# Turning the softmax maxima into rows: TensorE transposes and one transfer instead of VectorE transposes and four

### What does this kernel compute?

```python
query = seq2 + b_self
q = (query @ Wq + bq).reshape(b, l2, H, DH).transpose(0, 2, 1, 3)
k = (key @ Wk + bk).reshape(b, l1 + l2, H, DH).transpose(0, 2, 1, 3)
v = (value @ Wv + bv).reshape(b, l1 + l2, H, DH).transpose(0, 2, 1, 3)
score_prev = jnp.einsum('bhqd,bhkd->bhqk', q, k[:, :, :l1]) * SCALE
score_self = (q * k[:, :, l1:]).sum(-1, keepdims=True) * SCALE
score_prev = jnp.where(mask[:, None, None, :], score_prev, -jnp.inf)
weights = jax.nn.softmax(jnp.concatenate([score_prev, score_self], -1), axis=-1)
attn = jnp.einsum('bhqk,bhkd->bhqd', weights[..., :-1], v[:, :, :l1])
attn = attn + weights[..., -1:] * v[:, :, l1:]
x = x + attn.transpose(0, 2, 1, 3).reshape(b, l2, H * DH) @ Wo + bo
...
x = x + layernorm(x + relu(x @ w1 + b1) @ w2 + b2) * gamma + beta    # w1, w2, ... chosen per batch
x = x + (x @ W[subject].T + bias)                                    # chosen per batch
x = x + pooled(x)        # 256 x 256 masked softmax of one score a token, times x
```

### What was edited?

The DVE transposes, their tiles `mT` and the four transfers per half go. In their place TensorE transposes the maxima of one half against the identity, once per block of 128 queries (two for each half, four a step), into bank `M[0]`, partitions 0 to 7; ScalarE copies the 8 x 256 result into a new tile `mrow`, and one transfer takes it to `qst`. `mneg` now has a layout of (block, head). Half 0 of batch t+1 is turned after `scores(5)`, ahead of the first weighted sum of step t, and half 1 of batch t after `scores(0)` and the second weighted sum of the step before. The waits on the transfers change with their number.

```diff
 PIECES = [
-    (0, "pv1", -1, 3), (1, "ks", 1, 2), (1, "h", -2, 1), (2, "num0", -1, 0),
+    (0, "pv1", -1, 3), (0, "m1", 0, 0), (1, "ks", 1, 2), (1, "h", -2, 1), (2, "num0", -1, 0),
     (2, "num1", -1, 1), (2, "q", 2, 3), (3, "srep", -3, 2), (3, "ad", -2, 0), (3, "k", 2, 1),
-    (4, "ss", 1, 2), (4, "v", 1, 0), (5, "pT", -3, 1), (5, "aT", -1, 2), 
+    (4, "ss", 1, 2), (4, "v", 1, 0), (5, "pT", -3, 1), (5, "aT", -1, 2), (5, "m0", 1, 0),
     (5, "pv0", 0, 3), (6, "x2T", -2, 1), (6, "pool", -3, 0), (6, "wo", -1, 3), (7, "vs", 1, 2),
...
         mx = [sb(f"mx{i}", [P, 2, H]) for i in range(2)]
-        mneg = [sb(f"mneg{i}", [P, 2 * H], F32R) for i in range(2)]
-        mnegc = [a[:, :].rearrange("p (h c) -> p c h", c=2) for a in mneg]
-        mT = [sb(f"mT{i}", [P, P // 4]) for i in range(2)]
+        mneg = [sb(f"mneg{i}", [P, 2, H], F32R) for i in range(2)]
+        mrow = sb("mrow", [PAIRS, 2, P], F32R)
         earg = sb("earg", [P, 2, H])
...
-            def maxima_put(half, b, par):
-
-                pairs = slice(PH * half, PH * half + PH)
-                sp.wait_ge(sem(f"mT{half}"), done(b))
-                for a in range(4):
-                    rows = slice(32 * a + H * half, 32 * a + H * half + H)
-                    sp.dma_start(qst[par][MROW:P:64, pairs, :].rearrange("e p (c a j) -> e p c a j", c=2, a=4)[:, :, :, a, :].bitcast(F32),
-                                 mT[half][rows, :]).then_inc(sem(f"mput{half}"), 16)
-
             def fold_load(j):
...
                 if on["C"]:
-                    maxima_put(1, t, par)
+                    sp.wait_ge(sem("mrow1"), done(t))
+                    sp.dma_start(qst[par][MROW:P:64, PH:PAIRS, :].bitcast(F32), mrow[:, :, :].bitcast(F32)).then_inc(sem("mput1"), 16)
                 if on["G"]:
...
                 if on["B"]:
-                    maxima_put(0, t + 1, odd)
+                    sp.wait_ge(sem("mrow0"), done(t + 1))
+                    sp.dma_start(qst[odd][MROW:P:64, 0:PH, :].bitcast(F32), mrow[:, :, :].bitcast(F32)).then_inc(sem("mput0"), 16)
                 if isinstance(t, int) and t == 0:
...
             READER = {"q": (("qf", 1, 1),), "k": (("kf", 1, 1),), "ks": (("prod", 1, 1),), "v": (("v", 1, 1),),
-                      "vs": (("vself", 1, 1),), "ss": (("nself", 1, 1),), "num0": (("nv", 2, 1),), "num1": (("nv", 2, 2),),
+                      "vs": (("vself", 1, 1),), "ss": (("nself", 1, 1),), "m0": (("mrow0", 1, 1),),
+                      "m1": (("mrow1", 1, 1),), "num0": (("nv", 2, 1),), "num1": (("nv", 2, 2),),
                       "aT": (("aTlo", 1, 1),), "wo": (("x1", 1, 1),), "x1T": (("x1Tlo", 1, 1), ("x1bT", 1, 1)),
...
                     if on["C"] and pair % PH == 0:
-                        pe.wait_ge(sem(f"mput{pair // PH}"), done(t, 64))
+                        pe.wait_ge(sem(f"mput{pair // PH}"), done(t, 16))
                     if on["B"] and pair % PH == 0:
...
+                def rows_of_maxima(half, b, i):
+                    free(f"m{half}")
+                    pe.wait_ge(sem(f"mneg{half}"), done(b))
+                    for c in range(2):
+                        last = nc.tensor.transpose(bank[f"m{half}"][0:8, c * P:c * P + P],
+                                                   mneg[i][:, c, 8 * half:8 * half + 8].bitcast(F32), ident[:])
+                    last.then_inc(sem(f"m{half}_pe"), 1)
+
                 def project(name, w, src):
...
                     scores(4)
+                    rows_of_maxima(0, t + 1, odd)
                     scores(5)
...
                     weighted(1, t - 1, odd)
+                if on["C"]:
+                    rows_of_maxima(1, t, par)
                 scores(1)
...
                     turn(bank["aT"], att).then_inc(sem("aT_pe"), 1)
+                if on["B"]:
+                    rows_of_maxima(0, t + 1, odd)
                 if on["C"]:
...
                     copy(vself[:], halves("vs")).then_inc(sem("vself"), 1)
+
+                def maxima_out(half, b):
+
+                    act.wait_ge(sem(f"m{half}_pe"), done(b))
+                    act.wait_ge(sem(f"mput{1 - half}"), done(b - 1 + half, 16))
+                    copy(mrow[:], bank[f"m{half}"][0:PAIRS, 0:S].rearrange("p (c q) -> p c q", c=2)).then_inc(sem(f"mrow{half}"), 1)
...
                     values_out()
+                    maxima_out(0, 0)
                     own_values_out()
...
                     own_high()
+                if on["C"]:
+                    maxima_out(1, t)
                 if on["G"]:
...
                     copy(aT[0][:], halves("aT")).then_inc(sem("aThi"), 1)
+                if on["B"]:
+                    maxima_out(0, t + 1)
                 if on["F"]:
...
                 nc.vector.memset(vaug[i][:, :, :, DH:DH + 1], 1.0).then_inc(sem("vaug_set"), 1)
-            for i in range(2):
-                nc.vector.memset(mneg[i][:].bitcast(F32), 0.0).then_inc(sem("mneg_set"), 1)
-            dve.wait_ge(sem("mneg_set"), 2)
             after(nc.vector.memset(rec[:], 0.0))
...
                     dve.wait_ge(sem("maxed"), before(b, 8 * half + 8))
-                    nc.vector.scalar_tensor_tensor(out=mnegc[i][:, :, hs], in0=mx[i][:, :, hs], scalar=-1.0,
-                                                          in1=nself[i][:, :, hs], op0=ALU.mult,
-                                                   op1=ALU.min).then_inc(sem(f"mneg{half}"), 1)
-
-                def maxima_turn(half, b, i):
-
-                    dve.wait_ge(sem(f"mneg{half}"), done(b))
-                    dve.wait_ge(sem(f"mput{half}"), done(b - 1, 64))
-                    nc.vector.transpose(mT[half][:], mneg[i][:].bitcast(F32)).then_inc(sem(f"mT{half}"), 1)
+                    dve.wait_ge(sem(f"m{half}_pe"), done(b - 2))
+                    return nc.vector.scalar_tensor_tensor(out=mneg[i][:, :, hs], in0=mx[i][:, :, hs], scalar=-1.0,
+                                                          in1=nself[i][:, :, hs], op0=ALU.mult, op1=ALU.min)
...
                     own_negated()
-                    maxima(0, t + 1, odd)
-                    maxima_turn(0, t + 1, odd)
+                    maxima(0, t + 1, odd).then_inc(sem("mneg0"), 1)
                     for u in range(8, UNITS):
                         unit(u)
-                    maxima(1, t + 1, odd)
-                    maxima_turn(1, t + 1, odd)
+                    maxima(1, t + 1, odd).then_inc(sem("mneg1"), 1)
                     output_bias()
                     return
                 if on["C"]:
                     dve.wait_ge(sem("mneg1"), done(t))
                     dve.wait_ge(sem("mneg0"), done(t))
                     dve.wait_ge(sem("eself"), done(t - 1))
-                    nc.vector.tensor_tensor(earg[:], mnegc[par].bitcast(F32), nself[par][:],
+                    nc.vector.tensor_tensor(earg[:], mneg[par][:].bitcast(F32), nself[par][:],
                                             ALU.subtract).then_inc(sem("earg"), 1)
...
                 if on["B"]:
-                    maxima(0, t + 1, odd)
+                    maxima(0, t + 1, odd).then_inc(sem("mneg0"), 1)
                 if on["F"]:
...
                     nc.vector.bn_aggr(mv[:, 1, :], st[:, 1, :]).then_inc(sem("var"), 1)
-                if on["B"]:
-                    maxima_turn(0, t + 1, odd)
                 unit(10)
...
                 if on["B"]:
-                    maxima(1, t + 1, odd)
+                    maxima(1, t + 1, odd).then_inc(sem("mneg1"), 1)
                 if on["F"]:
                     third(0, t - 2)
-                if on["B"]:
-                    maxima_turn(1, t + 1, odd)
                 if on["E"]:
```

### What does the profiler show before the change?

One profiled execution on the slowest core, in us unless ns is written; L12 is line 12 of the kernel. 1 busy time (PEld: TensorE's weight loads), 2 busy tenths in 40 slices (PEclk: granted clock), 3 DMA queues, 4 the chain that ended last, 5 costly groups with the idle time before them and its releaser, 6 DMA issues. The chain is left out here.

```text
span 956.9 us, 27946 instructions
## 1 busy us (share of the span) xinstructions
PE 915.0 (96%) x8564; PEld 764.2 (80%) x8564; DVE 695.3 (73%) x1608; ACT 641.1 (67%) x1377; POOL 608.0 (64%) x771
## 2 busy tenths in 40 slices
PE   8899999999999999999999999999999999999855
PEld 7787788888888888888888888888888888877544
DVE  7765777877777778777777777777777777776442
ACT  2355677777677777776777777767777776677541
POOL 5333777767666777666676766666777676655551
PEclk9999999999999999999999999999999999999876
DMA  5544335344433444444334444443353444432311
GB/s 199 173 138 142 114 110 158 128 147 156 132 126 114 143 142 139 146 145 134 117 122 148 138 133 156 139 130 122 119 156 126 145 156 135 122 108 74 96 43 34
DMA packets 113193, 124.55 MB, mean 130 GB/s; under 512 B 23525, under 2 KB 95094, under 8 KB 113142
## 3 DMA queue, kind: packets, MB, share of 16 engines
q1 hardware_dynamic: 111846, 122.44, 40.5%
q10 hardware_dynamic: 1296, 1.46, 0.5%
HBM read 64.05 MB, written 8.96 MB: 76 GB/s over the span
## 5 line engine op out<-in xcount | busy, mean ns | idle before, releaser
L1132 DVE TENSOR_REDUCE mx<-SN 128x2 f32<-128x512 f32 x504 | 324.1, 685 | 72.4 <-PE SN L519 72.2
L890 ACT ACTIVATE pt<-ST 128x512 f32<-128x512 f32 x512 | 278.1, 599 | 81.1 <-PE ST L515 79.3
L515 PE MATMUL ST<-qst,kst 64*128 64x256 f32 x1024 | 187.9, 305 | 12.2 <-DVE mx L1132 4.5
L515 PEld LDWEIGHTS ST<-qst,kst 64*128 64x128 f32 x1024 | 136.1, 186 | 68.0 <-issue 26.4
L519 PE MATMUL SN<-kst,qst 63*128 63x256 f32 x1008 | 184.2, 305 | 0.1
L519 PEld LDWEIGHTS SN<-kst,qst 63*128 63x128 f32 x1008 | 132.8, 186 | 0.8 <-issue 0.4
L494 PE MATMUL PV<-pt,vaug 128*32 128x256 f32 x2048 | 125.1, 385 | 0.0
L748 POOL TENSOR_TENSOR ss<-xsin,ss 128x512 fp32r<-128x512 f32 x32 | 41.4, 1292 | 121.9 <-ACT ss L868 113.9
L494 PEld LDWEIGHTS PV<-pt,vaug 128*32 128x32 f32 x2048 | 60.4, 110 | 43.7 <-issue 6.6
L417 PE MATMUL M<-lwp,x2T 128*128 128x320 f32 x384 | 70.8, 321 | 1.0 <-DVE ob L1316 1.0
L748 POOL TENSOR_TENSOR x2T<-x2f,x2T 128x512 fp32r<-128x512 f32 x32 | 41.2, 1287 | 44.2 <-ACT x2T L868 44.2
(11 more groups left out here) (140 smaller groups left out, 2088.1 us busy)
## 6 DMA issues: line engine op xcount, KB each, us to landing
qst<-qp SPq DMA_DIRECT2D x186, 128.0 KB
kst<-kp SPq DMA_DIRECT2D x186, 128.0 KB
xsin<-in_xsT SPq DMA_DIRECT2D x31, 512.0 KB, 3.4
adw<-in_wad SPq DMA_DIRECT2D x32, 322.5 KB, 3.9
pm<-in_pmask SPq DMA_DIRECT2D x32, 257.0 KB, 2.7
xr<-in_x SPq DMA_DIRECT2D x32, 256.0 KB, 4.2
lwf<-in_lwT SPq DMA_DIRECT2D x32, 256.0 KB, 3.1
out<-ob SPq DMA_DIRECT2D x32, 256.0 KB, 2.1
```

The lines of the kernel that those rows point to most:

```text
L515: keys = nc.tensor.matmul(ST[e][:, half * S:half * S + S], kst[par][lo_:lo_ + MROW + 1, pair, half * P:half * P + P], qst[par][lo_:lo_ + M ...
L890: nc.scalar.activation(pt[:, g, :, j, :], ST[s % 2][:].rearrange("p (h q) -> p h q", h=2), ACT.Exp, scale=SCALE).then_inc(sem("exp_done"), 1)
L1132: nc.vector.tensor_reduce(out=mx[odd][:, :, 8 * (s // 8) + PH * (1 - s % 2) + s // 2 % PH], in_=(ST if isinstance(t, int) and t == -1 and ...
```

### How fast was the old version?

| | before |
|---|---|
| time of the profiled execution | 958.85 us |
| its span in the trace | 956.9 us |
| TensorE busy | 915.0 us (96%), 8564 matmuls |
| VectorE busy | 695.3 us (73%) |
| ScalarE busy | 641.1 us (67%) |
| GpSimd busy | 608.0 us (64%) |
| granted TensorE clock | 0.979 of full, over the span |
| VectorE transposes mT<-mneg | 64 of 205 ns (mean between 200 and 840 us) |
| transfers qst<-mT | 256 of 2 KB |

### Faster or slower?

New time over old: 1.013, so slower.

The changed kernel takes 972.6 us (median of 4 runs, 971.67 to 976.18) against 960.4 us before (958.85 to 962.91), a ratio of 1.013 with a 95% interval of 1.011 to 1.015: slower, by 12 us. The profiled execution has a span of 969.7 us, against 956.9.

The account below looks back on a forecast made before the run. The prediction took TensorE to bound the kernel, busy 637.25 of 640 us between 200 and 840 us. It summed 959 + 14 (transposes) + 1 (new waits) - 2 (old wait, overlap) = 972 us, between 966 and 978.

Parts of the forecast that it names:

- What comes back from the removed work: Two VectorE transposes and eight transfers per batch removed; TensorE waited for these transfers once, so at most 2.0 us returns.
- 109 ns for each transpose: On TensorE's queue, each new transpose costs 109 ns and little less, as its 8-column weight load overlaps the matmul before.
- The gross sum of 14.0 us: Four transposes per batch added to TensorE's queue, 128 in all, at 0.109 us each: 14.0 us more.
- The 2 us taken off: Subtracted from the whole time: the one wait for the old transfers, and whatever overlap the narrow tiles find; 2 us.
- New waits, 1 us, at the transposes of yn above all: ScalarE's copies ahead of the activations writing yn may hold up its transposes a little more often; 1 us added.
- The way to the other side: Narrow transposes nearly vanish beside the weighted sum's matmuls, fewer transfers save microseconds in opening and last batches: 957 us; no separate chance.

### Why was the prediction right?

The forecast was 972 us and the kernel takes 972.6, and the mechanism is the one that was named. That the two are so close is partly luck: the forecast added 13 us (14 for the transposes, 1 for new waits, less 2) to a time before of 959.0 us, and measured were 12.2 us over 960.4; and inside the 13, one term was too large and the 2 us taken off had reasons that the runs do not bear out.

**The cause.** TensorE was busy 637 of 640 us in the steady part (200 to 840 us), so four more transposes per batch are paid on its queue. With these transposes alone added to the kernel before, and nothing removed, it took 971.7 us, 1.0129 of before (1.0107 to 1.0152), as the whole change does (1.013). With the bank waits, the signals and ScalarE's copies of the new way, but without the transposes, it took 961.2 us, 1.0004 of before. The main cause is settled: it is the transposes' time on TensorE.

**What comes back from the removed work: rightly taken as next to nothing.** VectorE lost 64 transposes of 205 ns, and the queue had 64 transfers for 256. The kernel that kept them all beside the new transposes was no slower than the change (971.7 and 972.6 us).

**109 ns for each transpose: right as the price of one more.** With each of them issued twice a step grew by 0.43 us, 107 ns for each of four. The forecast that 8 columns of weights instead of 128 would save little held too: the record of the load fell from 140 to 86 ns, but two more of the narrow transposes still added about 0.22 us at either place. The Trainium skill, "TensorE: Matmul & The Clock Gate", "Back-to-back issue gap", has N / 2.4 + 2.5 ns for an isolated matmul, 56 ns for 128 columns, which it says is too little in a stream that also loads weights. The f32 transposes of this kernel stand about 107 ns apart, and the measurement decides.

**The gross sum of 14.0 us: too large, for a reason that was not seen.** The step grew by 0.35 us and not by 4 x 0.107 = 0.43, so the steady part costs 11.2 us. The two that stand behind four other transposes (those of `nv`) add 0.22 us. The two ahead of the second pair of heads' scores, `scores(1)`, add 0.13 to 0.16, since TensorE had waited there for a maximum of VectorE in nearly every step, and the transposes run in that wait. Before the change `scores(1)` started 2.02 or 2.08 us after the weighted sum ahead of it; the transposes now start 1.87 us after it and take 0.31 us. With the two transposes moved behind `scores(1)` that wait came back (2.02 and 2.21 us), and the whole stretch up to the next matmuls took 2.92 us in the mean for 2.86.

**The 2 us taken off: not borne out.** They stood for an overlap of narrow tiles and for the return of the one 2.0 us wait for the old transfers. The first has no row behind it. The second went, but the first 60 us show no gain from it: TensorE's matmuls of the second scores waited 2.8 us there for VectorE, for 1.5 before.

**New waits, 1 us, at the transposes of yn above all: not seen there.** They waited 3.5 us in all, for 4.6 before. TensorE's matmuls of the scores waited 5.7 us for ScalarE's exponentials, for 3.7 before, but its idle time as a whole did not grow (40.8 us of the span after, 41.9 before). The microsecond or two beyond 11.2 lies mostly in the opening steps, which differ from trace to trace; why is open.

**The way to the other side** (narrow transposes that nearly vanish, and a shorter way in the opening, 957 us) had neither part: the transposes cost 107 ns each, and the opening gave nothing that can be measured.

### What carries over to other kernels?

Where one engine is busy 99% of a stretch, price every instruction that moves onto it by the distance from start to start of its like in the trace, not by its record (273 ns here for 107 ns of queue), and give nothing for what leaves the other engines. Then look at the wait that the newcomer stands in front of: work placed into a wait that is there anyway is partly free (two transposes lengthened that stretch by 0.13 to 0.16 us here, and by 0.20 in the mean when they were moved behind the wait). A consumer of it on an engine that works in order needs its place chosen as carefully: the same two transposes, one group of matmuls later, cost another 0.35 us a step, nearly all of it because ScalarE's copy stood waiting ahead of its exponentials. With the copy moved further down, the step was 27.87 us, for 27.84.

### What did the runs show that was not expected?

- A transpose of a 128 x 8 tile costs TensorE about as much as one of 128 x 128: issued twice, each adds about 107 ns, and four of 128 x 128 (those of `nv`) take 0.43 us to the start of the next. The moving side, the 128 columns of the identity, is the same in both.
- What a group of transposes takes to the start of the next group depends on its neighbours: the same two took 0.31 us ahead of scores or of the weighted sum, and 0.14 us between scores and the own keys. The cause was not tried.
- A copy of 0.36 us on an engine with a quarter of its time free made the steady step 0.35 us longer, when the matmuls that it waits for were issued one group later; that kernel took 984.3 us, 1.0270 of before, where the change has 1.013. With the copy moved down its list the steady step came back to 27.87 us, but the whole stayed at 982.2 us: TensorE waited up to 3.2 us for transfers queued behind that of the maxima, and its granted clock was 0.66 and 0.74 of full in the stretches around the ends of those waits. How much of the loss each of them makes is open.
